# A two-layer residual product with low-rank branches: all batches through layer 1 first, and layer 2 by Strassen's seven products on batch pairs

**Profile.** How to read it: one execution, slowest core, us unless ns; L and a number is a source line. 1 busy time by engine, 2 the same in 40 slices (tenths; PEclk the granted TensorE clock), 3 DMA queues, 4 the chain that set the end, 5 groups by cost and what they waited for, 6 DMA issues and landing times.

```text
span 2904.9 us, 37686 instructions
## 1 busy us (share of the span) xinstructions
PE 2875.4 (99%) x12672; PEld 2379.4 (82%) x12672; DVE 1169.0 (40%) x1392; ACT 683.2 (24%) x873; POOL 138.8 (5%) x267
## 2 busy tenths in 40 slices
PE   7999999999999999999999999999999999999998
PEld 5888888888888888888888888888888888888887
DVE  4334444334433434334434344433434433444332
ACT  3222222222222222222222222222222222222221
POOL 1000000000000000000000000000000000000000
PEclk9999999999999999999999999999999999999999
DMA  5324342244432344324342344432344224342331
GB/s 184 101 87 145 133 141 89 93 141 139 134 99 92 134 152 118 101 90 152 136 129 89 99 144 145 117 101 101 137 141 119 96 105 144 134 116 94 103 109 69
DMA packets 95769, 345.10 MB, mean 119 GB/s; under 512 B 12564, under 2 KB 12564, under 8 KB 94740
## 3 DMA queue, kind: packets, MB, share of 16 engines
q1 hardware_dynamic: 74164, 269.53, 28.1%
q0 software_dynamic: 21600, 75.51, 7.9%
HBM read 311.44 MB, written 33.55 MB: 119 GB/s over the span
## 4 chain that ended last, share of the span: by engine, by line
PE 99%; DMA 1%; DVE 0%; SPq 0%; issue 0%; ACT 0%; POOL 0%; POOLq 0%; DVEq 0%
PE sums L342 32%; PE sums L344 32%; PE sums L343 32%; PE sums L371 1%; PE h_sum L363 1%; PE h_sum L362 1%; DMA b_raw<-xT 0%; DMA w_raw<-w0T 0%; DVE x_lo L269 0%; DVE w_lo L253 0%; ACT x_hi L207 0%; ACT w_hi L197 0%; SPq L129 0%; DVE out_slots L318 0%; DVE out_slots L324 0%
## 5 line engine op out<-in xcount | busy, mean ns | idle before, releaser
L342 PE MATMUL sums<-x_hi,w_hi 128*128 128x512 f32 x4096 | 1594.6, 389 | 20.1 <-DVE x_lo L269 20.1
L343 PE MATMUL sums<-x_lo,w_hi 128*128 128x512 f32 x4096 | 1594.1, 389 | 0.0
L344 PE MATMUL sums<-x_hi,w_lo 128*128 128x512 f32 x4096 | 1594.1, 389 | 0.0
L197 ACT ACTIVATE w_hi<-w_raw 128x1024 fp32r<-128x1024 f32 x512 | 514.7, 1053 | 2142.7 <-PE sums L371 1086.9
L342 PEld LDWEIGHTS sums<-x_hi,w_hi 128*128 128x128 f32 x4096 | 769.3, 188 | 181.1 <-DVE x_lo L269 21.4
L343 PEld LDWEIGHTS sums<-x_lo,w_hi 128*128 128x128 f32 x4096 | 769.2, 188 | 159.8
L344 PEld LDWEIGHTS sums<-x_hi,w_lo 128*128 128x128 f32 x4096 | 769.2, 188 | 159.8
L253 DVE TENSOR_TENSOR w_lo<-w_raw,w_hi 128x1024 fp32r<-128x1024 f32 x512 | 602.7, 1219 | 12.9 <-ACT w_hi L197 12.9
L318 DVE SCALAR_TENSOR_TENSOR out_slots<-sums,bias_sb,x_lo 128x512 f32<-128x512 f32 x128 | 96.1, 751 | 779.7 <-PE sums L371 779.7
L288 DVE TENSOR_TENSOR out_slots<-sums,x_lo 128x512 f32<-128x512 f32 x128 | 88.6, 692 | 662.1 <-PE sums L344 662.1
L186 POOL DMA_DIRECT2D yT<-out_slots x128 | 69.3, 541 | 2521.6 <-DVE out_slots L324 2333.2
(11 more groups left out here) (25 smaller groups left out, 206.0 us busy)
## 6 DMA issues: line engine op xcount, KB each, us to landing
w_raw<-w0T SPq DMA_DIRECT2D x256, 512.0 KB, 4.5
w_raw<-w1T SPq DMA_DIRECT2D x256, 512.0 KB, 4.4
yT<-out_slots POOLq DMA_DIRECT2D x128, 256.0 KB, 2.3
x_raw<-xT POOLq DMA_DIRECT2D x57, 512.0 KB, 4.3
b_raw<-lora_b POOLq DMA_DIRECT2D x64, 128.0 KB, 5.7
b_raw<-xT POOLq DMA_DIRECT2D x4, 512.0 KB, 8.6
a_raw<-lora_a POOLq DMA_DIRECT2D x8, 128.0 KB, 6.8
x_raw<-xT SPq DMA_DIRECT2D x1, 512.0 KB, 3.4
```

The source lines that it names most:

```text
L197: act.activation(w_hi[s][:, ks], w_raw[s][:, ks], ACT.Copy).then_inc(w_hi_done, 1)
L342: pe.matmul(sums[s][:], w_hi[s][:, k, :], hi[:, k, :], start=(k == 0), stop=False)
L343: pe.matmul(sums[s][:], w_hi[s][:, k, :], lo[:, k, :], start=False, stop=False)
L344: mm = pe.matmul(sums[s][:], w_lo[s][:, k, :], hi[:, k, :], start=False, stop=last and k == KT - 1)
```

**Starting point.**

- time, median of 3 runs: 2906.18 us (2905.38 to 2907.47)
- span of the profiled execution: 2904.9 us
- TensorE matmuls: 2875.4 us (99%), 12672 instructions
- VectorE: 1169.0 us (40%)
- ScalarE: 683.2 us (24%)
- GpSimd: 138.8 us (5%)
- DRAM read, written: 311.44 MB, 33.55 MB; 119 GB/s over the span
- mean granted TensorE clock: 0.999

**Computes.**

```python
# 8 batches, 512 tokens, 2048 features, all float32
def layer0(x, weight, adapter_ids):              # weight: 8 x 2048 x 2048
    return jnp.einsum('bsi,boi->bso', x, weight[adapter_ids])

def layer1(x, slot, W, b, lora_As, lora_Bs):     # W: 2048 x 2048, one for all batches; rank 16
    base_out = jnp.einsum('bti,oi->bto', x, W) + b
    lora_h = jnp.einsum('bti,bir->btr', x, lora_As[slot])
    return base_out + 2.0 * jnp.einsum('btr,bro->bto', lora_h, lora_Bs[slot])

x = x + layer0(x, L0_cond_weight, itok_B_3_7)
x = x + layer1(x, itok_B_0_23, L1_cond_W, L1_cond_b, L1_cond_lora_As, L1_cond_lora_Bs)
```

**Change tried.** The kernel has two phases. Phase one runs layer 1 for all eight batches and stores its result (x1s) and the low-rank products to DRAM. Beside it, in each batch, one sixteenth of layer 2's weight rows is combined into the seven left factors of Strassen's scheme, split, and stored to DRAM (w1s). The residual now takes one addition from the raw input, which stays in SBUF whole (x_raw). In phase two, two batches side by side form the right factor; its quarters are 1024 features by 512 tokens (xq), and four accumulators in SBUF (c_sum) start from the residual. For each pair and each of seven products, VectorE forms the factor's sum of quarters into PSUM (add_terms), ScalarE and VectorE split it (xc), TensorE makes eight tiles of eight blocks with ready-split weights of 1 MB a tile (wl, three buffers), and VectorE adds each tile to one to four accumulators. GpSimd's queue stores the results, and loads the next pair's quarters and accumulators.

```diff
--- before.py
+++ after.py
+PRODUCTS = 7
+B11, B12, B21, B22 = range(4)
+C11, C12, C21, C22 = range(4)
+TERMS = [None, (B11, B12), (B12, B11, B22), None, (B22, B12), None, (B11, B12, B21, B22)]
+PLAIN = [B11, None, None, B21, None, B22, None]
+ADD_TO = [(C11, C12), (C12,), (C12,), (), (), (), ()]
+SUB_FROM = [(C22, C21), (C22,), (C22, C21), (), (C22, C21), (), ()]
+FINAL = [None, None, None, C11, C22, C12, C21]
...
+    WL = 3
+    XCS = 12
+    ACC = 4
...
+    x1s = scratch("x1s", (NB, NT, P, TOK))
+    w1s = scratch("w1s", (PRODUCTS, HALF, P, 2, HALF, P))
+    hs = scratch("hs", (NB, P, TOK))
+    bs = scratch("bs", (NB, 2, P, HALF * P))
...
+            c_sum = sb2("c_sum", [P, 4, HALF, TOK])
+            xq_low = sb2("xq_low", [P, 2, HALF, TOK])
+            xq_top = sb2("xq_top", [P, 2, HALF, TOK])
+            wl = [sb2(f"wl{i}", [P, 2, HALF, P], F32R) for i in range(WL)]
+            xc = [sb2(f"xc{i}", [P, 2, TOK], F32R) for i in range(XCS)]
...
+        term = banks[0:2]
+        acc = banks[3:3 + ACC]
+        low_rank = banks[7]
...
+            sp.wait_ge(w_ready, TILES * PARTS)
+            sp.wait_ge(q_stored[0], NB * 4 * 16)
+            sp.wait_ge(q_stored[1], NB * 3 * 16)
+            sp.wait_ge(tile_done, TILES - 1)
+            for pair in range(PAIRS):
+                for p in range(PRODUCTS):
+                    for m in range(HALF):
+                        n = pair * PER_PAIR + p * HALF + m
+                        if n >= WL:
+                            sp.wait_ge(acc_done, n - WL + 1)
+                        sp.dma_start(wl[n % WL][:].bitcast(F32), w1s[p, m]).then_inc(wl_loaded[n % WL], 16)
...
+            load_q(0)
+            for b in range(NB):
+                for t in range(NT):
+                    n = b * NT + t
+                    s = n % 2
+                    pool.wait_ge(x1_sum, n + 1)
+                    pool.dma_start(x1s[b, t], x1_raw[s][:]).then_inc(x1_stored[s], 16)
+                    if b < NB - 1 and t % KX == KX - 1:
+                        load_x(b + 1, t // KX)
...
+                    if t % 2 == 0 and 2 <= t <= 2 * PRODUCTS:
+                        i = t // 2 - 1
+                        pool.wait_ge(q_ready, b * PRODUCTS + i + 1)
+                        pool.dma_start(w1s[i, b], q_out[i % 2][:].bitcast(F32)).then_inc(q_stored[i % 2], 16)
+                    if t == 14 and b < NB - 1:
+                        load_q(b + 1)
+            def load_xq(pair, q):
+                top, right = q // 2 == 0, q % 2
+                tiles = slice(0, HALF) if top else slice(HALF, NT)
+                pool.dma_start(xq[q], x1s[2 * pair + right, tiles].rearrange("t p n -> p t n")
+                               ).then_inc(xq_loaded[q], 16)
+            def load_c(pair, q, m):
+                pool.dma_start(c_sum[:, q, m, :], x1s[2 * pair + q % 2, m + HALF * (q // 2)]
+                               ).then_inc(c_loaded[m], 16)
...
+            pool.wait_ge(q_stored[0], NB * 4 * 16)
+            pool.wait_ge(q_stored[1], NB * 3 * 16)
+            load_xq(0, B11)
+            load_xq(0, B12)
+            pool.wait_ge(tile_done, TILES)
+            for m in range(HALF):
+                for q in range(4):
+                    load_c(0, q, m)
+                if m == 1:
+                    load_xq(0, B22)
+                if m == 3:
+                    load_xq(0, B21)
+            pool.wait_ge(h_ready, NB * (NG // 2))
+            pool.dma_start(hs[NB - 1], h_mix[:].bitcast(F32)).then_inc(h_stored, 16)
+            pool.wait_ge(h_stored, NB * 16)
...
+            for pair in range(PAIRS):
...
+                for p in range(3, PRODUCTS):
+                    q = FINAL[p]
+                    if p < PRODUCTS - 1:
+                        if p == 4:
+                            pool.wait_ge(acc_done, pair * PER_PAIR + p * HALF)
+                        if p == 5:
+                            pool.wait_ge(low_rank_done, (pair + 1) * HALF)
+                        load_bm(pair, FINAL[p + 1])
+                    if p == PRODUCTS - 1 and pair < PAIRS - 1:
+                        pool.wait_ge(xc_ready, (pair + 1) * PER_PAIR)
+                        for i in (B11, B12, B22, B21):
+                            load_xq(pair + 1, i)
+                    for m in range(HALF):
+                        if p == 4:
+                            pool.wait_ge(c22_ready, pair * HALF + m + 1)
+                        else:
+                            pool.wait_ge(acc_free, pair * PER_PAIR + p * HALF + m + 1)
+                        pool.dma_start(yT[2 * pair + q % 2, m + HALF * (q // 2)], c_sum[:, q, m, :]
+                                       ).then_inc(y_stored[q][m % 2], 16)
+                        if pair < PAIRS - 1 and m > 0:
+                            pool.wait_ge(y_stored[q][(m - 1) % 2], (pair * (HALF // 2) + (m - 1) // 2 + 1) * 16)
+                            load_c(pair + 1, q, m - 1)
+                    if pair < PAIRS - 1:
+                        pool.wait_ge(y_stored[q][1], (pair + 1) * (HALF // 2) * 16)
+                        load_c(pair + 1, q, HALF - 1)
...
+            for pair in range(PAIRS):
+                for p in range(PRODUCTS):
+                    for k in range(HALF):
+                        g = pair * PER_PAIR + p * HALF + k
+                        slot = xc[g % XCS]
+                        if g == 0:
+                            act.wait_ge(tile_done, TILES)
+                        if g == 7:
+                            act.wait_ge(x1_ready, TILES)
+                            for s in range(2):
+                                act.wait_ge(x1_stored[s], TILES // 2 * 16)
+                        if g == 8:
+                            h_hi(NB - 1)
+                            act.wait_ge(h_stored, NB * 16)
+                        if g >= XCS:
+                            old, old_k = divmod(g - XCS, HALF)
+                            if old_k < HALF - 1:
+                                act.wait_ge(xc_free, old * (HALF - 1) + old_k + 1)
+                            else:
+                                act.wait_ge(acc_done, (old + 1) * HALF)
+                        if TERMS[p] is None:
+                            act.wait_ge(xq_loaded[PLAIN[p]], (pair + 1) * 16)
+                            source = xq[PLAIN[p]][:, k, :]
+                        else:
+                            act.wait_ge(term_done, chunks_with_sum(g + 1))
+                            source = term[g % 2][:]
+                        act.activation(slot[:, 0, :], source, ACT.Copy).then_inc(xc_hi_done, 1)
...
+                    dve.tensor_tensor(x1_raw[s][:], sums[s][:], x_raw[:, t, :], ALU.add).then_inc(x1_sum, 1)
...
+            def add_terms(g):
+                pair, p, k = g // PER_PAIR, g // HALF % PRODUCTS, g % HALF
+                if g >= PAIRS * PER_PAIR or TERMS[p] is None:
+                    return
+                into = term[g % 2][:]
+                t = TERMS[p]
+                for q in t:
+                    dve.wait_ge(xq_loaded[q], (pair + 1) * 16)
+                dve.wait_ge(xc_ready, g - 1)
+                steps = [(xq[t[0]][:, k, :], xq[t[1]][:, k, :])] + [(into, xq[q][:, k, :]) for q in t[2:]]
+                ops = [ALU.subtract, ALU.subtract, ALU.add]
+                before = sum(max(0, len(TERMS[h // HALF % PRODUCTS] or ()) - 2) for h in range(g))
+                for i, (one, two) in enumerate(steps):
+                    if i > 0:
+                        dve.wait_ge(term_part, before + i)
+                    last = i == len(steps) - 1
+                    dve.tensor_tensor(into, one, two, ops[i]).then_inc(term_done if last else term_part, 1)
...
+            for pair in range(PAIRS):
+                for p in range(PRODUCTS):
+                    for m in range(HALF):
+                        n = pair * PER_PAIR + p * HALF + m
+                        bank = acc[n % ACC][:]
+                        c = [c_sum[:, q, m, :] for q in range(4)]
+                        top, low = bias_sb[:, m:m + 1], bias_sb[:, m + HALF:m + HALF + 1]
+                        dve.wait_ge(acc_done, n + 1)
+                        if p == 0:
+                            dve.wait_ge(c_loaded[m], (pair + 1) * 4 * 16)
+                        for q in SUB_FROM[p]:
+                            op = dve.tensor_tensor(c[q], c[q], bank, ALU.subtract)
+                            if p == 4 and q == C22:
+                                op.then_inc(c_part, 1)
+                        for q in ADD_TO[p]:
+                            op = dve.tensor_tensor(c[q], bank, c[q], ALU.add)
+                        if p in (3, 5):
+                            op = dve.scalar_tensor_tensor(out=c[FINAL[p]], in0=bank, scalar=top, in1=c[FINAL[p]],
+                                                          op0=ALU.add, op1=ALU.add)
+                        if p == 6:
+                            op = dve.scalar_tensor_tensor(out=c[C21], in0=c[C21], scalar=low, in1=bank,
```

(286 more changed lines are left out.)

281 lines of the change are left out of this document (128 added, 153 removed).

**After the run.** Run time went down by 4.5%.

| | before | after |
|---|---|---|
| time, median | 2905.89 us | 2774.45 us (2774.33 to 2775.01, 4 runs) |
| ratio to before | | 0.9548 (95% interval 0.9534 to 0.9561) |
| span of the profiled execution | 2904.9 us | 2772.9 us |
| TensorE busy, matmuls | 2875.4 us, 12672 | 2707.6 us, 11904 |
| TensorE idle in the span | 29.5 us | 65.3 us |

The two spans differ by 132.0 us: TensorE's busy time falls by 167.8 us, and its idle time rises by 35.8 us. Phase two begins near 1468 us.

The account below looks back on a forecast made before the run. TensorE was taken to set the end, so 768 fewer matmuls (174 us) turn 2906 into 2732 us; added waits give 2732 + 10 + 4 + 18 + 30 + 12 = 2806. Predicted 2805 us, range 2760 to 2855.

Parts of the forecast that it names:

- Waits between batches in phase one: Phase one, between batches: last input chunk loads only after the last residual, missing the need by about 1.5 us seven times: 10 us.
- The opening of phase two: Where phase two begins: the last tile must be drained and split first, adding 4 us.
- the first pair's transfers: First pair of phase two: 12.6 MB queued before a store product two needs, plus 8.4 MB weights; 64 us against 43: 30 us.
- Products with sums of quarters: Phase two: last four blocks wait for operand slots; four-quarter sum some 14 us against about 10; 18 us over four pairs.
- Later pairs' bursts: Phase two, pairs after the first: transfers prefetched in bursts make waits of 12 us.
- Start and end "both stay": TensorE's idle time at the kernel's two ends, 20.1 us at the start and 9.5 at the end, stays.
- The rival: Phase two: transfers bound it, 336 MB at 214 GB/s taking 1570 us against 1244 of matmuls; about 3050 us; chance of slower 0.06.

**Why the prediction was right, and which terms were mis-sized.**

The main cause of the outcome is the number of matmuls: 768 fewer, at 227 ns each, on an engine that sets the end almost everywhere. With the 768 put back into phase two and nothing else changed, the kernel took 2949.2 us, 174.7 us more; the prediction had said 174. That the time was 2774 us and not 2732 is the price of having two phases, measured with equal matmuls as 43.0 us over the kernel before. The prediction expected 74 us there; its terms, one by one:

1. *Waits between batches in phase one, 10 us: measured 0.2 us.* The prediction let the last input chunk, which loads only after the last residual, come 1.5 us too late seven times. The order is as foreseen, but TensorE waited at one boundary alone: there the load was issued at 926.6 us, landed after 5.4 us and was split by 934.4 us, 0.2 us late. That chain of 7.7 us is longer than the predicted 6.6 us (4.3 us of landing and two splits). Mis-sized was the time that TensorE leaves for it: 5.1 us by the prediction (6.6 less 1.5), some 7.5 us in the trace.
2. *The opening of phase two, 4 us, and the first pair's transfers, 30 us: measured 14.2 + 16.9 + 2.7 us of waits, 33.8 in all.* That the sums agree is luck. The opening was put at the draining and splitting of the last tile; but product one needs its first quarter, 2 MB that GpSimd, in its own order, issues only after the store of the last tile and that then need 10.8 us. The order is the smaller part: issued 6.6 us earlier, the quarter took 15.0 us beside three weight tiles that loaded at the same time, and the opening was still 11.6 us. The second wait was foreseen, a store (the last low-rank product) behind 12.6 MB that product two needs. With that store alone on SyncE's queue it landed in 6.5 instead of 41.3 us and the kernel took 2761.65 us, 12.8 us less. The predicted 30 us was not worked out to its end: 64 us of transfers less 43 us of matmuls are 21. And the 64 us came from 21 MB at 330 GB/s. The first two quarters, 4.2 MB, were left out, some 27 MB moved between 1468 and 1541 us (an estimate from the bandwidths of that stretch), and the full engines moved 411 to 425 GB/s.
3. *Products with sums of quarters, 18 us: measured 6.4 us in later products,* four waits of 1.6 us in the four-quarter product and none for the smaller sums. The prediction gave VectorE 14 us for the sixteen operations ahead of the last blocks, and the failed step was the 0.22 us that it added for each dependence. That gap had come from a row of the kernel before in which, by the trace, a separate semaphore increment and a register operation stand between the two operations; which of them makes the gap was not tried. In the sum of quarters the next operation starts 0.03 us after the end of the one it depends on.

TensorE's waits after 1600 us (us in total, times, longest us), then VectorE's timeline before the last four-quarter product:

```profile
PE bank L654 <- DVE xc L551: 6.4, 4, 1.6
```

```profile
2711.37 0.75 DVE L574 SCALAR_TENSOR_TENSOR c_sum<-bank,bias_sb,c_sum 128x512 f32<-128x512 f32 x1 [4.32 <-PE bank L668]
2712.04 0.69 DVE L542 TENSOR_TENSOR bank<-xq_top 128x512 f32<-128x512 f32 x1
2712.76 1.44 DVE L542 TENSOR_TENSOR bank<-bank,xq_low 128x512 f32<-128x512 f32 x2
...
2721.95 1.50 DVE L551 TENSOR_TENSOR xc<-bank,xc 128x512 fp32r<-128x512 f32 x2
```

The sixteen operations, from 2712.04 us to the end of the last line at 2723.45 us, take 11.4 us, not the 14 us that were worked out with the gaps.

4. *Later pairs' bursts, 12 us: measured 0 on TensorE.* The bursts do come late for VectorE, which after 1600 us waited for accumulators nine times, 48.8 us in all and 12.8 us at the longest. TensorE has four result banks; at 5.4 us of matmuls a tile it runs on for some 16 us before it needs one back (an estimate; fewer banks were not tried).

```profile
DVE c_sum L568 <- DMA c_sum<-x1s: 48.8, 9, 12.8
```

5. *Start and end "both stay": they fell by 3.7 and 0.9 us.* The first waits come to 16.4 us instead of 20.1; all chunks of the first input now have a buffer of their own, which is the likely reason and was not tried.
6. *Left out of the sum: the clock.* After the waits of 14.2 and of 16.9 us TensorE's granted clock is 0.5 of full speed, 1.2 GHz, and 17 matmuls in all start 0.43 us or more before the next one instead of 0.23, some 3.7 us. Over the span the busy time per matmul rises from 226.9 to 227.5 ns, 6.5 us over 11,904 matmuls; what makes the rest of it was not followed up.

Windows of the change's kernel after the wait of 16.9 us (TensorE busy and matmuls, granted clock, DMA share, GB/s):

```profile
1538.00:1541.00 3.00, 0.29 (x1) 0.50 0.79 266
1541.00:1543.00 2.00, 2.00 (x5) 0.50 0.61 240
1543.00:1545.00 2.00, 2.00 (x6) 0.50 0.32 129
1545.00:1547.00 2.00, 2.00 (x10) 0.99 0.00 0
```

Five or six matmuls go through in 2 us where ten do at the full clock. The Trainium skill, "TensorE: Matmul & The Clock Gate", section "What's actually happening", says that the throttled clock is the default and that activity releases it; these windows agree, 0.50 after the wait and 0.99 from 1545 us.

The measured terms add up: 33.8 + 6.4 + 0.2 of waits, less 4.6 at the ends, plus 6.5 of longer busy time make 42.3 us, beside the 43.0 us measured with equal matmuls. The over-estimates of points 1, 3 and 4 come to 33 us, about the 31 us by which the predicted time was too long.

The rival, that transfers bound phase two and make the kernel slower, held only in the first 73 us of it. There the DMA engines were full, and once the store no longer waited, loading the first quarters earlier brought nothing (2761.4 against 2761.65 us). It had priced all of phase two at 214 GB/s, from a window of the kernel before in which the engines were busy to 0.66 only; from 1840 to 2080 us 256 GB/s moved, at a share of 0.73, and TensorE never idled. After 1600 us TensorE waited 6.4 us in 1173.

**What to carry to other kernels.**

Where one engine sets the end in almost every slice, the price of its removed instructions can be counted (here 174 us predicted, 174.7 us when they were put back), and the uncertainty lies in the seams that the new order makes: look there for what each queue holds ahead of the transfer that the next stage needs. A small store that frees memory does not belong behind megabytes of prefetch; on another queue it cost this kernel 12.8 us less. Before a gap between two instructions is taken from a row as the cost of a dependence, see what else stands between them.

**What the runs showed of the hardware.**

- The same 256 KB store took 41.3 us on GpSimd's queue behind 12.6 MB of loads, some 9 MB of them still to move, and 6.5 us on SyncE's, with the DMA engines full when it was issued (share 1.02 in both). In the seven batches before, without that backlog, it took 2.5 to 5.6 us on GpSimd's queue. The Trainium skill, "DMA: Bandwidth & Descriptors", section "Queues, rings and completion order", says that each DMA engine takes turns between the queues that have work for it; the 6.5 us agree. The Trainium skill, on the same page, "DMA: Bandwidth & Descriptors", section "Issuing engines are not separate DMA queues", says that issuing from several engines saves only the time of issuing; here it saved 34.8 us of landing, so for a transfer behind others the measurement decides against it.
- Full DMA engines moved 411 to 425 GB/s over 34 us while matmuls ran, more than the 330 GB/s that the busy share of the kernel before gave.
